# Computing eight experts on routed tokens only, instead of on every token

**Profile.** One profiled execution on the slowest core, in us unless ns is written; L12 is line 12 of the kernel. 1 busy time (PEld: TensorE's weight loads), 2 busy tenths in 40 slices (PEclk: granted clock), 3 DMA queues, 4 the chain that ended last, 5 costly groups with the idle time before them and its releaser, 6 DMA issues. The chain is left out here.

```text
span 1401.5 us, 16618 instructions
## 1 busy us (share of the span) xinstructions
PE 1374.3 (98%) x6448; PEld 1123.2 (80%) x6448; DVE 942.4 (67%) x1470; ACT 723.8 (52%) x893; POOL 135.7 (10%) x96
## 2 busy tenths in 40 slices
PE   7999999999999999999999999999999999999998
PEld 5889877777997777789877777997777777888886
DVE  6237778765778778467778764778778565665554
ACT  4334565667345665753565667335665852233332
POOL 5130000101200100110000101200100000000000
PEclk9999999999999999999999999999999999999999
DMA  6620001002300000221001002310000245121211
GB/s 221 228 102 20 12 1 35 24 1 79 99 6 7 24 12 23 65 84 30 12 1 34 23 1 79 98 38 20 23 13 23 71 129 166 43 68 45 68 45 60
DMA packets 50072, 74.72 MB, mean 53 GB/s; under 512 B 8240, under 2 KB 30512, under 8 KB 50000
## 3 DMA queue, kind: packets, MB, share of 16 engines
q1 hardware_dynamic: 44112, 51.71, 11.9%
q0 software_dynamic: 5888, 22.03, 5.1%
HBM read 56.75 MB, written 16.84 MB: 53 GB/s over the span
## 5 line engine op out<-in xcount | busy, mean ns | idle before, releaser
L766 DVE TENSOR_TENSOR work<-banks,work 128x1024 fp32r<-128x1024 f32 (+3 forms) x248 | 294.2, 1186 | 153.9 <-ACT banks L700 151.6
L699 ACT ACTIVATE work<-banks 128x1024 fp32r<-128x1024 f32 (+3 forms) x248 | 247.3, 997 | 275.3 <-PE banks L887 275.3
L746 DVE TENSOR_REDUCE a_m_part<-banks 128x1 f32<-128x384 f32 (+1 forms) x640 | 329.4, 539 | 68.6 <-PE banks L861 57.8
L895 PE MATMUL banks<-work,values_hi 128*97 128x512 f32 (+1 forms) x960 | 302.1, 396 | 0.0
L700 ACT ACTIVATE banks<-banks 128x1024 f32<-128x1024 f32 (+3 forms) x248 | 246.2, 993 | 0.0
L861 PE MATMUL banks<-a_kt_hi,a_q_hi 96*128 96x384 f32 (+1 forms) x640 | 202.2, 344 | 4.4 <-DVE a_m_part L746 4.2
L885 PE MATMUL banks<-a_q_hi,a_kt_hi 97*128 97x512 f32 (+1 forms) x480 | 190.4, 397 | 2.4 <-DVE work L766 2.4
L886 PE MATMUL banks<-a_q_lo,a_kt_hi 96*128 96x512 f32 (+1 forms) x480 | 190.1, 396 | 0.0
L887 PE MATMUL banks<-a_q_hi,a_kt_lo 96*128 96x512 f32 (+1 forms) x480 | 189.1, 394 | 0.0
L895 PE MATMUL banks<-work,values_lo 128*97 128x512 f32 (+1 forms) x480 | 189.1, 394 | 0.0
L895 PEld LDWEIGHTS banks<-work,values_hi 128*97 128x97 f32 (+1 forms) x960 | 154.4, 163 | 40.0 <-ACT group_result L709 2.2
(11 more groups left out here) (130 smaller groups left out, 1798.2 us busy)
## 6 DMA issues: line engine op xcount, KB each, us to landing
landing<-context_t POOLq DMA_DIRECT2D x14, 768.0 KB, 7.8
landing<-w_e SPq DMA_DIRECT2D x8, 1024.0 KB, 5.2
queries_t<-queries_leaving SPq DMA_DIRECT2D x24, 256.0 KB, 2.8
queries_landing<-queries_t POOLq DMA_DIRECT2D x16, 384.0 KB, 3.9
sums_spread<-softmax_sums SPq DMA_DIRECT2D x16, 384.0 KB, 3.1
attended_t<-group_result SPq DMA_DIRECT2D x16, 384.0 KB, 3.1
values_lo<-attended_t SPq DMA_DIRECT2D x8, 768.0 KB, 5.8
landing<-wq_t SPq DMA_DIRECT2D x4, 768.0 KB, 6.6
```

The source lines that it names most:

```text
L699: nc.scalar.activation(p_at(0, g)[0:m, cols], s_in[:, cols], ACT.Exp, scale=SCALE)
L746: nc.vector.reduce_max(m_part[:, j, c:c + 1], m_ps[:, n % 2, 0:CHUNKS[c][1]], AX_X).then_inc(mm_reduced, 1)
L766: nc.vector.tensor_tensor(p_at(1, g)[0:m, cols], full[:, cols], p_at(0, g)[0:m, cols], ALU.subtract).then_inc(p_split if whole else p_half ...
L895: last = nc.tensor.matmul(o_ps[0:R, half, :], stationary, moving, start=(t == 0 and n == 0), stop=(t == NTL - 1 and n == 2))
```

**Old kernel.**

| | value |
|---|---|
| time, median of 3 runs | 1404.55 us |
| the profiled execution: its own time / its span | 1403.35 / 1401.5 us |
| TensorE busy (PE) / weight load (PEld) | 1374.3 us (98%) / 1123.2 us (80%) |
| VectorE / ScalarE / GpSimd busy | 942.4 (67%) / 723.8 (52%) / 135.7 us (10%) |
| granted TensorE clock, mean | 0.997 |

**Task.**

```python
def _L0_ffn_ref(x, W_gate, b_gate, W_e, b_e):
    TOP_K = 2
    logits = x @ W_gate + b_gate
    _, top_idx = jax.lax.top_k(logits, TOP_K)
    y_all = jax.nn.relu(jnp.einsum('bsd,edh->bseh', x, W_e) + b_e)
    y = jnp.take_along_axis(y_all, top_idx[..., None], axis=2)
    return y.mean(axis=2)
...
x = x + _L0_xattn_ref(_layernorm(x, axis=-1), ctx_4096, ...)
x = x + _L0_ffn_ref(_layernorm(x, axis=-1), ...)
```

**Patch.** Each token row (512 features, its number, padding) is written by an indirect transfer to two slots in DRAM, one in the region of each of its two experts. Counting matmuls and VectorE give the slots. 23 tiles of 128 slots are planned, the first five when six of the eight token tiles are counted; a plan says which rows, which expert's weights and which bias a tile takes. A tile is loaded, transposed (four transposes), split, multiplied (12 matmuls), and added to the rows of the output in DRAM by an indirect accumulating transfer of GpSimd. `x1` is stored to the output earlier. An add waits for the three adds ahead of it where the expert changes. The weights of all experts stay on chip: four are loaded in attention, four in the output stage. The slots are emptied in attention, and splitting the attended tiles moves from VectorE to GpSimd in part.

```diff
@@ in attention, on SyncE
+                empty(b * KV + kv)
...
+                if kv == KV - 2:
+                    for e, (raw, loaded) in enumerate(zip(first_raw, first_loaded)):
+                        sp.dma_start(raw, we_v[:, e, :, :]).then_inc(loaded, 16)
@@ GpSimd
+            def split_o(n):
+                pool.wait_ge(o_hi_done, n - AHEAD + 1)
+                nc.gpsimd.tensor_tensor(o_lo[n % SLOTS], o_lo[n % SLOTS].bitcast(F32), o_hi[n % SLOTS],
+                                        ALU.subtract).then_inc(o_split, 1)
+
+            def place_rows(n):
+                pool.wait_ge(xn_done, n + 1)
+                pool.wait_ge(id_done, n + 1)
+                pool.wait_ge(slots_done, n + 1)
+                for k in range(2):
+                    pool.indirect_dma_start(x_slots, bass.IndirectOffsetOnAxis(ap=slots[:, n, k:k + 1], axis=0),
+                                            xs[:, n % RING, :], None).then_inc(rows_placed[n % RING], 16)
...
+            def add_rows(j):
+
+                turn = None
+                if j > 0:
...
+                    turn = pool.value_load(turn_plan[0:1, j:j + 1], min_val=0, max_val=16)
+                    for d in range(1, 4):
+                        if j >= d:
+                            pool.wait_ge(added[(j - d) % 4], turn + 16 * ((j - d) // 4 + 1))
+                    pool.sem_inc(turn_come, 1)
+                pool.wait_ge(r_done, j + 1)
+                pool.wait_ge(ids_done, j + 1)
+                pool.indirect_dma_start(out, bass.IndirectOffsetOnAxis(ap=ids[:, j:j + 1], axis=0), r[:, j % 4, :], None,
+                                        compute_op=ALU.add).then_inc(added[j % 4], 16)
@@ VectorE, the end of its part
+            route(NT - 1)
+            split_x(0)
+            split_x(1)
+            find_slots(NT - 1)
+            split_x(2)
+            split_x(3)
+            make_plan()
+            split_later(4)
+            split_later(5)
...
+            for j in range(TILES):
+                dve.wait_ge(y_done, j + 1)
...
+                nc.vector.tensor_tensor(z[:, j % 2, :], ey_at[j % 4], b_bc[:, j % 3, :], ALU.add).then_inc(z_done, 1)
+                if j + XG < TILES:
+                    split_x(j + XG)
@@ TensorE
-            for t in range(2, NT):
...
-                expert_tile(0, 0, t)
-            expert(1, 1)
-            with pe.Fori(0, E // 2 - 1) as pair:
-                for s in range(2):
-                    expert(pair * 2 + (2 + s), s)
+            for i in range(NT):
+                attended(i)
+                if i >= 1:
+                    turn_x2(i - 1)
+            route(NT - 2)
+            turn_x2(NT - 1)
+            count(NT - 2)
+            route(NT - 1)
+            pe.wait_ge(early_planned, 1)
+            ahead = plan_of(0)
+            turn(0)
+            turn(1)
+            count(NT - 1)
+            turn(2)
+            turn(3)
+            for j in range(TILES):
+                slot, need = ahead
+                if j + 1 == EARLY_TILES:
+                    pe.wait_ge(planned, 1)
+                ahead = plan_of(j + 1) if j + 1 < TILES else None
+                expert_tile(j, slot, need)
+                if j + XG < TILES:
+                    turn(j + XG)
```

More of the change, by code:

```diff
@@ L7 @@
 F32R = mybir.dt.float32r
+I32 = mybir.dt.int32
 ALU = mybir.AluOpType
@@ L387, in attention @@
     o_v = o_dram.rearrange("(h d) t -> d h t", d=HD)
+    we_v = we.rearrange("e (c p) h -> p e c h", p=P)
+    slots_v = x_slots.rearrange("(n p) r -> p n r", p=P)
+    empty_v = empty_slots.rearrange("p (n r) -> p n r", r=ROW)
+    EXPERTS = empty_v.shape[1]
+    PER_GROUP = B * Q // P
+    assert slots_v.shape[1] == EXPERTS * PER_GROUP + EXPERTS - 1 and EXPERTS < B * KV - 1
     with ExitStack() as ctx:
@@ L1002, in output_router_experts @@
     KP = NK // PARTS
-    E0, T0 = 2 * NT, 2
+    HALF = NC // 2
+    TILES = TOP_K * NT + E - 1
+    FIRST = len(first_raw)
+    EMPTIED = 16 * (E + 1)
     x_v = x.rearrange("(t p) d -> t p d", p=P)
     o_v = o_dram.rearrange("(k p) t -> p k t", p=P)
-    we_v = we.rearrange("e (c p) h -> p (e c) h", p=P)
+    we_v = we.rearrange("e (c p) h -> p e c h", p=P)
+    empty_v = constants["empty_slots"].rearrange("p (n r) -> p n r", r=ROW)
     out_v = out.rearrange("(t p) h -> t p h", p=P)
-    assert E % 2 == 0 and H == D == BANK and NT == 8 and landing.shape[2] * landing.shape[3] * 2 >= NC * (H + 2 * P)
+    assert E == 8 and H == D == BANK and NT == 8 and NC == 4 and FIRST == 4
@@ L1012, in output_router_experts, with at @@
+    EARLY_FROM = 6
+    assert EARLY_TILES <= -(-(TOP_K * EARLY_FROM * P - E * (P - 1)) // P)
     with ExitStack() as ctx:
-        def sb(name, shape, dt=F32):
-            return ctx.enter_context(nc.sbuf_tensor(name, shape, dt))
+        taken = {}
+        def at(place, name, shape, dt=F32):
+            size = 4
+            for n in shape[1:]:
+                size *= n
+            offset = taken.get(place, places[place])
+            taken[place] = -(-(offset + size) // 32) * 32
+            return nc.alloc_sbuf_tensor_at(name, shape, dt, offset=offset)
@@ L1016, in sem @@
         def sem(name):
             return ctx.enter_context(nc.semaphore(name))
[L1019 to L1025, removed]
+        we_all = at("weights", "e_w", [P, E, 2, NC, H], F32R)
+        RING = 3
+        xs = at("small", "o_xs", [P, RING, ROW])
@@ new lines, in output_and_routed_experts @@
+        counting = at("small", "o_counting", [P, 2, P])
+        LONG = 2 * E * E + 2 * E + 1
+        table = at("small", "o_table", [P, LONG + TILES])
+        token_ids = at("small", "o_token_ids", [P, NT])
+        wg_sb = at("small", "o_wg", [P, NC, E])
+        bg_bc = at("small", "o_bg", [P, E])
+        stats = at("small", "o_stats", [P, NT, 6])
+        mean_var = at("small", "o_mean_var", [P, NT, 2])
+        var_eps = at("small", "o_var_eps", [P, NT])
+        std = at("small", "o_std", [P, NT])
@@ new lines, in output_and_routed_experts @@
+        rstd = at("small", "o_rstd", [P, NT])
+        logits = at("small", "o_logits", [P, 2, E])
+        above = at("small", "o_above", [P, E, E])
+        same = at("small", "o_same", [P, E, E])
+        rank = at("small", "o_rank", [P, E])
+        chosen = at("small", "o_chosen", [P, 2, E])
+        place = at("small", "o_place", [P, E])
+        placed = at("small", "o_placed", [P, E])
+        upper = at("small", "o_upper", [P, 1])
+        both = at("small", "o_both", [P, 1])
+        slots = at("small", "o_slots", [P, NT, 2], I32)
@@ new lines, in output_and_routed_experts @@
+        used = at("small", "o_used", [P, E])
+        row_plan = at("small", "e_row_plan", [1, TILES], I32)
+        bias_plan = at("small", "e_bias_plan", [1, TILES], I32)
+        slot_plan = at("small", "e_slot_plan", [1, TILES], I32)
+        need_plan = at("small", "e_need_plan", [1, TILES], I32)
+        turn_plan = at("small", "e_turn_plan", [1, TILES], I32)
+        ids = at("small", "e_ids", [P, TILES], I32)
+        expert_of = at("small", "e_expert_of", [1, TILES])
+        n_used = at("small", "e_n_used", [1, E])
@@ new lines, in output_and_routed_experts @@
+        n_tiles = at("small", "e_n_tiles", [1, E])
+        early_ends = at("small", "e_early_ends", [1, E])
+        ends = at("small", "e_ends", [1, E])
+        begun = at("small", "e_begun", [1, TILES])
+        taken_before = at("small", "e_taken_before", [1, TILES])
+        taken_here = at("small", "e_taken_here", [1, TILES])
+        row = at("small", "e_row", [1, TILES])
+        shift = at("small", "e_shift", [1, TILES])
+        real = at("small", "e_real", [1, TILES])
+        turned = at("small", "e_turned", [1, TILES])
@@ new lines, in output_and_routed_experts @@
+        assert taken["small"] <= places["weights"]
+        earlier = table[:, 0:E * E].rearrange("p (e j) -> p e j", e=E)
+        up_to = table[:, E * E:2 * E * E].rearrange("p (e j) -> p e j", e=E)
+        regions = table[:, 2 * E * E:2 * E * E + E]
+        tile_starts = table[:, 2 * E * E + E:2 * E * E + 2 * E]
+        tile_ends = table[:, 2 * E * E + E + 1:2 * E * E + 2 * E + 1]
+        numbers = table[:, LONG:]
+        tail_raw = at("tail", "e_tail_raw", [P, 2, HALF, H])
+        assert taken["tail"] <= places["keys_hi"]
@@ new lines, in output_and_routed_experts @@
+        later_raw = [values_raw[0][:], values_raw[1][:], tail_raw[:, 0, :, :], tail_raw[:, 1, :, :],
+                     keys_raw[:, 0, :, :], keys_raw[:, 1, :, :], gap_raw[0][:], gap_raw[1][:]]
+        x_sb = at("landing", "o_x", [P, 2, D])
+        x1 = at("landing", "x1", [P, 2, D])
+        x2_raw = at("landing", "x2_raw", [P, 2, NC, P])
+        assert taken["landing"] <= places["work"]
+        taken["landing"] = places["landing"]
+        r = at("landing", "e_r", [P, 4, H])
+        z = at("landing", "e_z", [P, 2, H])
@@ new lines, in output_and_routed_experts @@
+        assert taken["landing"] <= places["work"]
+        XG = 4
```

(293 more changed lines are left out.)

397 lines of the change are left out of this document (254 added, 143 removed).

**Forecast.** TensorE was taken to bound the end: 1404.5 us, less 103 for fewer tiles, plus 10 for the gap before them, 4 for plan and splits, 12 for adds, 3 for the last add, gives 1330 us, 80% between 1307 and 1356.

**After the run.** New time over old: 0.995, so faster.

The changed kernel takes 1396.36 us (median of 17 runs) against 1403.4 us before (17 runs): a ratio of 0.995, interval 0.9937 to 0.9963. It is faster, but by 7 us instead of the forecast 74.

The account below looks back on a forecast made before the run.

Parts of the forecast that it names:

- the count of the work taken from TensorE: Expert stage: 41 tiles fewer take off 113 us, four transposes for each of 23 add 10 us; TensorE gains 103 us.
- TensorE sets the pace of the 23 tiles: End of the kernel: only expert matmuls on the chain of waits, VectorE and ScalarE with slack; TensorE's 3.2 us a tile.
- The term for the adds: Adds into DRAM wait at expert changes, about 13 times in 23, 4 to 5 us each; 12 us over the stage.
- The clock: If TensorE's granted clock falls in the gaps, the time is some 10 us more.
- The start: Between last attention product and first expert tile: TensorE has little to do, a gap of some 10 us at 1216 us.
- The plan and the last weights: VectorE before its first bias add: plan 7 us, two experts' weight splits 2.29 us each; 4 us lost beyond PSUM cover.
- should hide: In attention: emptying slots and loading weights were expected to hide, with no term in the sum.

**Why the forecast had the right side and the wrong size.**

The forecast was 1330 us, the time 1396.4 us. That the kernel gets faster was right, with 7 us left of the forecast 74. Right too was the count of the work taken from TensorE: 41 tiles of twelve matmuls fewer and 92 transposes more; with 32 small counting matmuls, which the forecast left out, that gives the 6080 matmuls of the profile after, against 6448. Of the 103 us forecast for this, 65 us of busy time came off, and 87 us in a run without the waits told below, as part of what is left runs at the lower clock.

**The main cause.** The step that failed was that TensorE sets the pace of the 23 tiles, at 3.2 us each, with VectorE, ScalarE and the loads off the path. In the changed kernel a tile takes 5.6 us (bias adds of tiles 1 to 22 from 1265.0 to 1381.7 us, 21 steps), because two chains of transfers, each nearly as slow as the other, hold it:

- SyncE issues the rows of a tile only behind a bias load that waits for the bias add of the tile five back. In TensorE's program the transposes of these rows come after the matmuls of one more tile, so 3.2 us of work have to cover a bias add (0.7 us), SyncE's issue (2.6 us from 1290.26 to 1292.84 us) and the transfer (3.4 us), and TensorE waits though the tile itself is needed four tiles later. In the trace it waits 36.7 us for rows.
- The adds into DRAM wait for the ones ahead at each change of expert. In the run where the rows were not in the way, 13 of 22 steps are such waits: an add that waits starts 5.6 to 8.5 us behind its predecessor, the others 1.85 or 1.86 us, 101.6 us from first to last.

With the row loads put ahead of the bias loads the kernel took 1382.2 us. With adds that don't wait for each other (to rows of other tokens) it took 1396.4 us, nothing gained. With both it took 1343.9 us, with tiles 3.24 us apart and TensorE busy throughout. So these two limits together cost 52 us, and neither shows its size alone. The forecast had 12 us for the adds in it; the other 40 us are the larger part of the 66 us by which it missed.

**The term for the adds was too small.** The forecast had 13 waits at 4 to 5 us, 12 us in all, read from stores that landed in 2 to 3.1 us. An accumulating indirect add lands in 5.0 us, and behind a landing it takes GpSimd 0.9 us to issue the next one (1303.42 to 1304.34 us in the run with the rows out of the way). With the rows out of the way the waits cost 38 us (1382.2 less 1343.9). The Trainium skill's page "DMA: Bandwidth & Descriptors", section "Anatomy of one DMA — SWDGE (gpsimd) path", fits 2.0 us plus bytes over 436e3 for a transfer that GpSimd issues, an estimate of 2.6 us for these 256 KB; the trace has 5.0 us, and the measurement decides.

**The row loads had no term at all.** The forecast costed each engine's work and the first loads, not the order in which SyncE and TensorE meet the later ones. With adds out of the way they cost 52 us (1396.4 less 1343.9).

**The clock.** The forecast allowed 10 us if it falls in gaps. From 1265 to 1382 us the mean granted clock was 0.83 of the higher of its two levels (2.4 GHz, the lower one 1.2), after waits of some us between tiles, and a tile's matmuls took 3.1 to 5.5 us. In the run without waits it was 1.00 and a tile's matmuls took 2.8 us. So between the tiles the fall is a consequence of the waits and is in the 52 us.

**The start.** The forecast took the last attention product to end where it did; it ended 14 us later (1216.1 us before, 1230.3 us after, just ahead of the norm that waits for it). Some of this can be read in the traces. From the stage's first product to 1170 us TensorE stands idle for 8.5 us, 5.7 us of it for the first token tile's norm, against 2.3 us before; its granted clock from 1160 to 1180 us is 0.66 against 0.83; and the counting matmuls add 0.34 us a tile. Two runs tried to take the 14 us back, one with a rounding on ScalarE moved a step later (1409.3 us, 13 us slower), one with the first weight splits moved behind the first norm, on top of the run without limits (1351.7 us, 8 us slower); what sets it off stays open. That emptying and preloading "should hide" was not tried by itself.

**The plan and the last weights.** The forecast had 4 us for the plan and the split of two experts' weights on VectorE ahead of the first bias add. In the run without the two limits the first four tiles take 28.2 us where four at 3.24 us take 13, so 15 us are lost there, 11 more than forecast. TensorE waits 7.5 us of it for one split of rows; behind that wait stands ScalarE, whose rounding of the last experts' weights waits for GpSimd's split of 4.66 us and holds back the first Relu and the rounding of the rows. The term was priced as VectorE's work alone; no run takes this chain away.

Even with both limits away, 1343.9 us is 14 us above a forecast that holds 12 us for adds, so some 26 us are lost elsewhere. The 14 us of the late start and these 11 us account for them as the trace shows them; that the 14 us left equal the late start is a coincidence.

**What to carry to other kernels.**

A stage taken off the bottleneck engine must be costed as a loop: for each ring of buffers (buffers used in turn), follow what one turn waits for, through the queue that issues its loads in order and through the engine that meets them in program order, and divide by the tiles a turn carries. Where two chains are about as long, taking one away shows little; try them together before either is called harmless. An early load helps only if nothing slower stands ahead of it in its queue, and the use of it is not put ahead of work that is ready.

**What was not expected of the hardware.**

A VectorE operation that starts while GpSimd works on a tensor can take as long as that operation. A norm's last step of 128x512 took 0.55 us alone and 3.56 us when GpSimd's 3.52 us split had begun 0.24 us earlier; it ended 0.28 us behind it. In the kernel as changed even an operation on 128x1 elements took 3.12 us instead of 0.15 us while GpSimd split 128x1536 elements. In the run where one rounding on ScalarE came a step later, these steps met in most token tiles, and the kernel took 1409.3 instead of 1396.4 us. The Trainium skill's page "SBUF — State Buffer", section "SBUF: two separate sides", says that the ports the two engines share are "an exclusive lock, not a bandwidth split"; the trace agrees, with 3.56 against 0.55 us.

GpSimd needed 3.5 us for the split of 128x1536 elements that VectorE did in 1.75 us before.

Row loads and adds got slower as the tiles got faster (5.3 and 6.5 us to landing at 3.24 us a tile, 3.6 and 5.0 us at 5.6 us a tile), with a ring of four enough to hide both.
